# Moving evacuation and normalization work from ScalarE to VectorE, casting x in its DMA, and reordering the buffers around both

### What does this kernel compute?

```python
# 16384 rows x of 4096 values; _layernorm has eps 1e-5
q = jnp.einsum('bsD,Ddh->bsdh', x, Wq) + bq          # 128 dims x 32 heads
k = (jnp.einsum('bsD,Ddh->bsdh', x, Wk) + bk)[..., 0]
v = (jnp.einsum('bsD,Ddh->bsdh', x, Wv) + bv)[..., 0]
scores = jnp.einsum('bsdh,bse->bsde', q, k) * scale  # sums over h: one 128x128 per token
p = jax.nn.softmax(scores, axis=-1)
o = jnp.einsum('bsde,bse->bsd', p, v)                # broadcast over 32 heads
x = _layernorm(x + attn)
base_out = jnp.einsum('btd,od->bto', x, base_W) + base_b
...                                                  # 15-way router, top 8, rank-16 LoRA
x = _layernorm(x + base_out + lora)
```

### What was edited?

x is loaded by POOL's casting DMA straight into three bf16 buffers, interleaved with Wq, which has three buffers too; VectorE's cast is gone. In the attention stage ScalarE copies QKV of tile t+1 out of PSUM before the exp of tile t; the PSUM copies of `ln1` and `x1t` and the normalization move to VectorE, and the inverse root is exp(-0.5 ln(var+eps)). In the last slab the normalization also moves to VectorE, with one buffer for the row loaded back and two for the result.

```diff
-                for t in range(TILES):
-                    if t >= 1:
-                        sy.wait_ge(s_xc.h, t)
-                    ds_x.issue(sy, xf32[:], x_d[t * 128:(t + 1) * 128, :])
...
+                for t in range(TILES):
+                    if t >= 3:
+                        g.wait_ge(s_xev.h, 4 * (t - 3) + 4)
+                    ds_x.issue(g, xrows[t % 3][:], x_d[t * 128:(t + 1) * 128, :])
+                    for c in (2 * t, 2 * t + 1):
+                        if c >= 3:
+                            g.wait_ge(s_wqr.h, c - 2)
+                        ds_wq.issue(g, wqst[c % 3][:], wq_d[c * 128:(c + 1) * 128, :])
...
-                    s_xc.inc(v.tensor_copy(xrows[t % 2][:], xf32[:]))
...
+                def act_stats(t):
+                    s.wait_ge(s_stt.h, 5 * t + 1)
+                    s_stt.inc(s.activation(sdc[:], mv[:, 1:2], AF.Ln, bias=epsc[:]))
+                    s.wait_ge(s_stt.h, 5 * t + 3)
+                    s_stt.inc(s.activation(rstd[:], hlf[:], AF.Exp))
+
+                act_evac_qkv(0)
+                for t in range(TILES):
+                    if t + 1 < TILES:
+                        act_evac_qkv(t + 1)
+                    act_exp(t)
+                    if t >= 1:
+                        act_stats(t - 1)
+                act_stats(TILES - 1)
...
+                def dve_lnev(t):
+                    for piece in range(4):
+                        pp = pE if piece % 2 == 0 else pF
+                        v.wait_ge(s_ln.h, 4 * t + piece + 1)
+                        if t >= 1 and piece == 0:
+                            v.wait_ge(s_stt.h, 5 * (t - 1) + 1)
+                        s_le.inc(v.tensor_copy(pre1[:, piece * 1024:(piece + 1) * 1024],
+                                               pp[:]))
+
+                def dve_x1e(t):
+                    for q in range(4):
+                        v.wait_ge(s_x1.h, 4 * t + q + 1)
+                        pq2 = pE if q % 2 == 0 else pF
+                        dst = xT3[:, 8 * q:8 * q + 8, t * 128:(t + 1) * 128]
+                        s_x1e.inc(v.tensor_copy(dst, pq2[:].rearrange("p (c n) -> p c n",
+                                                                      c=8)))
...
+                    s_nm.inc(v.tensor_scalar(out=x1r[:], in0=pre1[:], scalar1=rstd[:],
+                                             scalar2=nmr[:], op0=ALU.mult, op1=ALU.add))
                 for t in range(TILES):
                     dve_pw(t)
-                    if t >= 1:
+                    if t >= 2:
+                        dve_x1e(t - 2)
+                    if t >= 1:
+                        dve_lnev(t - 1)
                         dve_stats(t - 1)
...
-        our = fc2.enter_context(nc.sbuf_tensor("our", [128, 2048], F32))
+        our = [fc2.enter_context(nc.sbuf_tensor(f"our{i}", [128, 2048], F32))
+               for i in range(2)]
...
+                            for half in range(2):
+                                hb = (2 * t + half) % 2
+                                if 2 * t + half >= 2:
+                                    ds_y.wait(v, 2 * t + half - 2)
+                                s_pcn.inc(v.tensor_scalar(
+                                    out=our[hb][:],
+                                    in0=pre2[0][:, half * 2048:(half + 1) * 2048],
+                                    scalar1=rs2[:], scalar2=nm2[:],
+                                    op0=ALU.mult, op1=ALU.add))
```

More of the change, by code:

```diff
@@ L153, in build_program @@
         s_vv = mk("vv"); s_bx1 = mk("bx1"); s_bx2 = mk("bx2"); s_b0d = mk("b0d"); s_xc = mk("xc")
-        ds_x = DStream(nc, sst, "dsx")
-        ds_wq = DStream(nc, sst, "dswq")
+        ds_x = DStream(nc, sst, "dsx", 3)
+        ds_wq = DStream(nc, sst, "dswq", 3)
         ds_fo = DStream(nc, sst, "dsfo")
@@ L188, in build_program @@
         p0 = ExitStack(); st.enter_context(p0)
-        xrows = [p0.enter_context(nc.sbuf_tensor(f"xrows{i}", [128, D], BF16)) for i in range(2)]
-        xf32 = p0.enter_context(nc.sbuf_tensor("xf32", [128, D], F32))
-        wqst = [p0.enter_context(nc.sbuf_tensor(f"wqst{i}", [128, D], BF16)) for i in range(2)]
+        xrows = [p0.enter_context(nc.sbuf_tensor(f"xrows{i}", [128, D], BF16)) for i in range(3)]
+        wqst = [p0.enter_context(nc.sbuf_tensor(f"wqst{i}", [128, D], BF16)) for i in range(3)]
         wq3 = wqkv[:].rearrange("p (c n) -> p c n", c=NCH)
@@ L234, in _ @@
                 s_bx.inc(v.reduce_sum(bqc[:], bqs[:], axis=AX.X), 1)
[L236 to L239, removed]
-                    s_xc.inc(v.tensor_copy(xrows[t % 2][:], xf32[:]))
                 for t in range(TILES):
-                    xcast(t)
                     for c in (2 * t, 2 * t + 1):
@@ L248, in _ @@
                             wqcol[:],
-                            wqst[c % 2][:].rearrange("p (d h) -> p d h", h=32),
+                            wqst[c % 3][:].rearrange("p (d h) -> p d h", h=32),
                             axis=AX.X))
@@ L257, in _ @@
                 for t in range(TILES):
-                    t_.wait_ge(s_xc.h, t + 1)
+                    ds_x.wait(t_, t)
                     for q in range(4):
@@ L265, in _ @@
                             last = t_.matmul(pq[:, cc * 128:(cc + 1) * 128],
-                                             xrows[t % 2][:, c * 128:(c + 1) * 128],
+                                             xrows[t % 3][:, c * 128:(c + 1) * 128],
                                              id128[:], start=True, stop=True)
@@ L280, in build_program @@
             barrier(blk, {
-                "gpsimd": [(ds_wq.sems[0], 16 * 16), (ds_wq.sems[1], 16 * 16), (s_cl2, 64), (s_bx2, 16)],
-                "sync": [(s_cl, 128), (s_bx1, 16), (ds_x.sems[0], 16 * 8), (ds_x.sems[1], 16 * 8)],
-                "vector": [(s_wqr, 32), (s_xc, TILES)],
+                "gpsimd": [(ds_x.sems[0], 16 * 6), (ds_wq.sems[0], 16 * 11), (s_cl2, 64), (s_bx2, 16)],
+                "sync": [(s_cl, 128), (s_bx1, 16)],
+                "vector": [(s_wqr, 32)],
                 "scalar": [(s_xev, 64)],
@@ L304, in build_program @@
         nmr = pa.enter_context(nc.sbuf_tensor("nmr", [128, 1], F32))
+        hlf = pa.enter_context(nc.sbuf_tensor("hlf", [128, 1], F32))
         with nc.Block() as blk:
@@ L457, in _, with act_evac_qkv @@
             def _(s):
-                def act_qkv_exp(t):
-                    par = t % 2
+                def act_evac_qkv(u):
+                    par = u % 2
                     pq = pA if par == 0 else pB
[L461 to L464, removed]
+                    s.wait_ge(s_qkv.h, u + 1)
+                    if u >= 2:
+                        ds_fo.wait(s, u - 2)
+                        s.wait_ge(s_vt.h, u - 1)
                     s.activation(qkr[par][:, 0:128], pq[:, 0:128], AF.Copy, scale=SCALE_Q)
@@ L467, in act_qkv_exp, with act_exp @@
                     s_qke.inc(s.activation(vr[par][:], pq[:, 256:384], AF.Copy), 3)
+                def act_exp(t):
                     for grp in range(16):
@@ L536, in dve_stats @@
                     s_stt.inc(v.bn_aggr(mv[:], bn6[:]))
-                    v.wait_ge(s_stt.h, 3 * t + 2)
-                    vst(v, v.reciprocal(rstd[:], sdc[:]))
-                    vwt(v)
+                    v.wait_ge(s_stt.h, 5 * t + 2)
+                    s_stt.inc(v.tensor_scalar_mul(hlf[:], sdc[:], -0.5))
+                    v.wait_ge(s_stt.h, 5 * t + 4)
                     s_stt.inc(v.scalar_tensor_tensor(nmr[:], mv[:, 0:1], -1.0, rstd[:],
                                                      ALU.mult, ALU.mult))
+                    v.wait_ge(s_stt.h, 5 * t + 5)
+                    if t >= 1:
+                        v.wait_ge(s_x1.h, 4 * t)
+                    s_nm.inc(v.tensor_scalar(out=x1r[:], in0=pre1[:], scalar1=rstd[:],
+                                             scalar2=nmr[:], op0=ALU.mult, op1=ALU.add))
                 for t in range(TILES):
                     dve_pw(t)
+                    if t >= 2:
+                        dve_x1e(t - 2)
                     if t >= 1:
+                        dve_lnev(t - 1)
                         dve_stats(t - 1)
+                dve_x1e(TILES - 2)
+                dve_lnev(TILES - 1)
                 dve_stats(TILES - 1)
+                dve_x1e(TILES - 1)
             barrier(blk, {
@@ L551, in build_program @@
                 "sync": [(ds_fo.sems[0], 16 * 8), (ds_fo.sems[1], 16 * 8), (ds_fi.sems[0], 16 * 32), (ds_fi.sems[1], 16 * 32)],
-                "vector": [(s_stt, 3 * TILES)],
-                "scalar": [(s_x1e, 4 * TILES)],
+                "vector": [(s_stt, 5 * TILES), (s_x1e, 4 * TILES), (s_nm, TILES)],
+                "scalar": [(s_ex, 16 * TILES)],
                 "tensor": [(s_x1, 4 * TILES)],
@@ L730, in build_program @@
         bnf = fc2.enter_context(nc.sbuf_tensor("bnf", [128, TILES * 96], F32))
-        pre2 = [fc2.enter_context(nc.sbuf_tensor(f"pre2_{i}", [128, D], BF16))
-                for i in range(2)]
```

(37 more changed lines are left out.)

### Where does the old version spend its time?

The page is one execution under the profiler, slowest core; times in us unless marked ns, Lnnn a source line. Parts: engine busy times, 40 slices in busy tenths (PEclk is TensorE's granted clock), DMA queues, the critical chain, the costliest instruction groups (busy, mean ns, idle before and its releaser), DMA issues. The chain is left out here.

```text
span 2827.8 us, 39579 instructions; the slowest of 8 cores (2803.4 to 2827.8 us)
## 1 busy us (share of the span) xinstructions
PE 1759.4 (62%) x15840; PEld 1389.6 (49%) x15840; DVE 481.7 (17%) x1205; ACT 751.4 (27%) x921; POOL 110.3 (4%) x127
## 2 busy tenths in 40 slices
PE   1111146565655555645541999999999999983330
PEld 0111134444444444434210888888888888872220
DVE  2465421111111111111035011111111111100000
ACT  1112124555545555545211100000000000012222
POOL 1111000000000000000100000000000000000000
PEclk9755556655665655665775999999999999996665
DMA  9888830000000000000800044323332324414444
GB/s 166 190 197 205 183 58 4 3 3 3 3 3 4 3 3 3 3 3 3 91 0 1 17 61 60 50 47 48 47 48 47 48 47 59 60 50 176 173 177 172
DMA packets 141868, 177.85 MB, mean 63 GB/s; under 512 B 28794, under 2 KB 129146, under 8 KB 129146
## 3 DMA queue, kind: packets, MB, share of 16 engines
q0 software_dynamic: 88512, 72.49, 18.6%
q1 hardware_dynamic: 53178, 102.84, 10.6%
HBM read 195.35 MB, written 51.38 MB: 87 GB/s over the span
## 5 line engine op out<-in xcount | busy, mean ns | idle before, releaser
L761 PE MATMUL pB<-slab,xT 128*128 128x256 bf16 x4096 | 483.4, 278 | 83.4 <-ACT outb L784 83.4
L761 PE MATMUL pA<-slab,xT 128*128 128x256 bf16 x4096 | 482.4, 277 | 77.0 <-ACT outb L784 74.6
L761 PEld LDWEIGHTS pB<-slab,xT 128*128 128x128 bf16 x4096 | 397.0, 99 | 150.0 <-issue 84.5
L761 PEld LDWEIGHTS pA<-slab,xT 128*128 128x128 bf16 x4096 | 396.7, 99 | 142.9 <-issue 78.1
L804 DVE BATCH_NORM_STATS2 bnf<-outb 128x6 f32<-128x256 bf16 x256 | 109.4, 427 | 1116.8 <-ACT outb L784 1116.8
L378 PE MATMUL pE<-qf 1*128 1x128 bf16 x1024 | 128.8, 301 | 170.0 <-DMA qf<-scr_qk 170.0
L265 PE MATMUL pE<-id,xrows 128*128 128x128 bf16 x256 | 32.4, 306 | 306.5 <-DVE xrows L240 298.6
L378 PEld LDWEIGHTS pE<-qf 1*128 1x128 bf16 x1024 | 97.1, 134 | 176.0 <-issue 175.0
L473 ACT ACTIVATE pbuf<-pE 128x1024 bf16<-128x1024 f32 x128 | 131.2, 1025 | 184.8 <-PE pE L378 176.7
L265 PEld LDWEIGHTS pE<-id,xrows 128*128 128x128 bf16 x256 | 24.8, 138 | 313.6 <-issue 313.6
L247 DVE TENSOR_REDUCE wqcol<-wqst 128x128 f32<-128x4096 bf16 x32 | 141.4, 4419 | 171.1 <-DMA wqst<-wq 170.9
(11 more groups left out here) (129 smaller groups left out, 1505.5 us busy)
## 6 DMA issues: line engine op xcount, KB each, us to landing
xf<-x SPq DMA_DIRECT2D x16, 2048.0 KB, 17.3
wqst<-wq POOLq DMA_DIRECT2D x32, 1024.0 KB, 15.4
slab<-wt POOLq DMA_DIRECT2D x64, 512.0 KB, 6.5
y<-our SPq DMA_DIRECT2D x32, 1024.0 KB, 3.9
pre<-outb SPq DMA_DIRECT2D x256, 64.0 KB, 1.6
pre<-pre SPq DMA_DIRECT2D x16, 1024.0 KB, 4.8
wqkv<-wk POOLq DMA_DIRECT2D x1, 1024.0 KB, 20.5
wqkv<-wv POOLq DMA_DIRECT2D x1, 1024.0 KB, 24.9
```

The lines of the kernel that those rows point to most:

```text
L761: t_.matmul(pq[:, 0:SLABW], xT3[:, c, t * 128:(t + 1) * 128], sl3[:, c, :], start=(c == 0), stop=False)
```

### What were the times without the change?

| what | value |
|---|---|
| time, median of 3 (lowest, highest) | 2834.4 us (2830.32, 2950.24) |
| the profiled execution's own time | 2829.65 us |
| its span, slowest core (cores 2803.4 to 2827.8) | 2827.8 us |
| busy: PE, DVE, ACT, POOL | 62%, 17%, 27%, 4% |
| load stage, about 0 to 382 us: DMA share, 100 to 300 us | 0.88, 0.86 |
| attention stage, about 382 to 1360 us: ACT busy in 700 to 1000 us | 156.46 of 300 us |
| attention stage: granted TensorE clock in 700 to 1000 us | 0.60 |
| FFN up to its last slab, 2000 to 2500 us: PE busy, clock | 500.00 of 500 us, 1.00 |
| last slab, 2530 to 2827 us: DMA share | 0.44 to 0.45 |
| ACT copy of 128x1024 f32 from PSUM to bf16 | 1025 ns |
| DVE copy of 128x128 f32 from PSUM to bf16 | 302 ns |
| DVE cast of 128x4096 f32 to bf16 in SBUF (L240) | 2293 ns |
| ACT normalization of 128x4096 bf16 (L489) | 3802 ns |
| ACT table load, two per attention tile | 1283 ns |
| issue of a Wq load on POOL | 1111 ns |

### Did it help?

The edit saved 8.6% of the run time.

The changed kernel took 2587.53 us (median; before 2833.71 us in the same comparison). The ratio is 0.9137, 95% interval 0.9117 to 0.9156: 8.6% faster, 245 us by the ratio. The ratio is taken from the executions in which neither die ran longer at a lower clock, while the medians are of all of them. The prediction said 2615 us, in a range of 2550 to 2690 us.

The account below looks back on a forecast made before the run. Each stage had its own bound: DMA engines for load, between-tile waits for attention, TensorE for the FFN, a serial chain for the last slab. 2834 - 25 - 125 - 70 = 2614 us; predicted 2615 us, range 2550 to 2690 us.

Parts of the forecast that it names:

- The normalization on VectorE: Attention stage, between two tiles: normalization estimated at 2.2 us on VectorE against 3.8 us on ScalarE.
- The early copy: Attention stage: copying QKV out of PSUM early takes the wait for ScalarE's normalization and the DRAM round trip off the path.
- 8 us a tile, 125 us: Attention stage: the gap between tiles' weighted sums falls from 33.2 to about 25 us, saving 125 us over 15 tiles.
- no more table loads than before: Attention stage: the changed chain between two tiles was taken to need no more table loads than the old kernel.
- The PSUM copies: Attention stage: a 128x1024 copy out of PSUM estimated at 1.2 us on VectorE, against 1.025 us on ScalarE.
- The way in which the kernel could have ended slower: PSUM copies of 2.4 us, eight with separate Ln and Exp table loads: about 2900 us; slower by over 2% had chance 0.02.
- The load stage, 25 us: Load stage: DMA engines bound it and keep their 330 us; 25 us of the 50 us of gaps is gained.
- three buffers each close the gaps between transfers: Load stage: three buffers each for x and Wq close some of the 50 us of gaps, gaining 25 us.
- The last slab, 70 us: Last slab: the serial chain of 18.5 us a tile loses 4.4 us a tile, 70 us over 16 tiles.
- The wait for the first y store: Last slab: this wait of 3.89 us falls away with the second result buffer.
- a store queueing a little longer behind two y stores: Last slab: the next store queues a little longer behind two y stores; no separate size given.
- The FFN between: FFN, between the changed stages: bound by TensorE, it keeps its time.

### Why was the prediction right, and which of its terms were off?

The kernel became 8.6% faster, 2833.7 to 2587.5 us (ratio 0.9137, 0.9117 to 0.9156), where 2615 us had been forecast. The sum was made stage by stage, and each stage came within 14 us of its term. The main cause lies in the attention stage, which lost 137 of the 242 us between the two spans because waits between engines went in every tile. The largest of them is worth some 76 us by itself: ScalarE's copy of the QKV product out of PSUM no longer stands behind the previous tile's layer norm. The normalization on VectorE is worth 58 us and the table loads that vanished 21 us, each measured by undoing it alone.

- **The early copy.** The forecast said that the QKV product waits in PSUM until ScalarE is through with the normalization, and then pays the round trip through DRAM, and that the early copy takes this off the path. Right. With the copy put back late the kernel took 2663.2 us (ratio 0.9404, 75.7 us more); with the early copy alone added to the old kernel it took 2755.3 us (0.9722, 78.8 us less). It is the largest single cause of the outcome.
- **8 us a tile, 125 us.** The gap between the last weighted sum of a tile and the first of the next was put at 25 us after 33.2 us, and measured 23.0 us; the stage gave 137 us. Two terms were mis-sized. The normalization on VectorE was put at 2.2 us and took 1.35 us (3.80 us on ScalarE). And the forecast allowed "no more table loads than before" where the tiles have none left: 29 of 1.28 us were gone. Sqrt put back cost 21 us, about 1.3 us a tile; the normalization put back on ScalarE cost 58 us. The shorter normalization (0.85 us) and the missing loads (1.3 us) are about the 2 us a tile between 25 and 23.0 us. The PSUM copies were sized right: 1.22 us on VectorE where 1.2 us was estimated, against 1.025 us on ScalarE.
- **The parts of the attention stage.** The early copy, the normalization and the table loads, undone one at a time, make 75.7 + 58 + 21 = 155 us, more than the 137 us of the stage. The difference has the size of what the rest of the move may cost: eight PSUM copies a tile that are 0.2 us longer each are 24 us over 15 tiles. That is an estimate, for the copies were not moved by themselves, and parts undone singly need not add up.
- **Ln and Exp.** The Trainium skill, page "ScalarE: Activation LUTs", section "Table sets: the hidden batching unit", says that one set holds both exp and ln, while exp and sqrt need two. The traces agree: there is no table load between Ln and Exp in the changed kernel's tiles, and with Sqrt put back there are two a tile.
- **VectorE's PSUM copies.** The way in which the kernel could have ended slower, PSUM copies growing in proportion from 302 ns for 128 columns to 2.4 us for 1024, did not come: 1024 columns took 1.22 us. (1224 - 302) / (1024 - 128) gives 1.03 ns a column and 170 ns fixed. The Trainium skill, page "VectorE: DVE Perf Modes", section "Why PSUM operands drop a tier", puts f32 from PSUM at the slowest mode; the rows agree, with 1.03 ns a column from PSUM against 0.56 ns for the f32 cast from SBUF (2293 ns for 4096).
- **The load stage, 25 us.** That its DMA engines bound it and keep their time was right: 330 us of transfers before, 337 us after. The step that failed is the cause of the gain: the forecast said that three buffers each close the gaps between transfers. With two buffers each the kernel took 2589.5 us (ratio 0.9115, 0.9087 to 0.9142) and the DMA share from 100 to 300 us stayed at 1.02. So what closed the gaps is in the rest of the change: x no longer goes through one f32 buffer that VectorE had to read before the next load could be issued, and everything runs on one casting queue. The trace of before fits the first: from 100 to 300 us each of the ten x loads was issued only after VectorE's cast of the tile before, for which the issuing queue waited 204.4 us in all (some 171 us of it the loads themselves, at 17.1 us each), while the Wq loads waited for VectorE before and after alike (186.7 us over 20 of them, 185.0 us over 22). Neither was tried by itself, so it stays open. The gain was 38.4 us on the slowest core.
- **The last slab, 70 us.** It gave 66.6 us. The wait for the first y store was rightly named: with one result buffer the stage took 276.0 us against 231.4 us, so 44.6 us hang on the second buffer. The faster halves, 1.36 us in place of 2.11 us, would give 24 us and so can account for the other 22 us; they were not tried by themselves. The second buffer is worth 2.8 us a tile and not the store's full 3.89 us: the small store that follows takes 5.3 us with two buffers and 3.7 us with one, while the load back takes 5.3 and 5.5 us. The forecast had that term, a store queueing a little longer behind two y stores.
- **The FFN between.** Its time was to stay, and did: 1091.2 and 1090.8 us.

### What carries over to other kernels?

An engine runs its program in order, so a cheap instruction that feeds a long latency (here 0.6 us of copies that start a round trip through DRAM) should stand ahead of any work that waits for another engine; look for results that sit finished while the engine that must pick them up idles on something else. When work moves between engines, size it on the new one and count what stands between the last event of one iteration and the first of the next; a busy share of 27% on ScalarE said nothing about the 58 us that its place in that chain cost. Before adding buffers against gaps between transfers, try with one fewer: here the third of each was worth nothing that the kernel's time shows.

### What did the runs show of the hardware?

A load of f32 that casts to bf16 on the way cost the DMA engines no less than a plain one of the same bytes read. Plain, x (33.6 MB read) took 27.0% of 382 us on the slowest core, 103 us of the 16 engines' time, and 24.1% and 24.8%, 92 and 95 us, on cores 1 and 6. On these two cores the casting queue moved the same other loads before (60.7%) as after, and with x on it its share became 88.9% and 88.3%: 108 and 105 us for x cast. The cast halved the bytes written and not the time.

The cores were not alike in the load stage before: the first QKV product started at 369.3 to 373.6 us on cores 1, 2, 4 and 6 and at 384.5 to 389.9 us on cores 0, 3, 5 and 7. In the changed kernel all eight lie between 348.2 and 351.6 us. The metric is the slowest core, so this stage gave it 38 us while the quicker cores gained about 20 us in it. Why the two groups differed was not tried.

VectorE normalized 128x4096 bf16 to bf16 in 1.35 us and 128x2048 bf16 to f32 in 1.34 us: with f32 results it took the same time for half the elements.
